# A six-stage decoder in Trainium2: key and value buffers for four sequences, division in place, loads in need order, and a table of priorities

### Which function is being tuned?

```python
x = x + L0_attn(_layernorm(x), q_heads, k_heads, v_heads, output_proj)     # 16 heads of 8, causal
x = x + L0_xattn(_layernorm(x), ctx, Wq, Wk, Wv, Wo, bo)                   # 8 heads of 64
x = x + L0_ffn(_layernorm(x), weight)                                      # ternary weight, rounded activations
x = x + L1_attn(_layernorm(x), Wqkv, Wout)                                 # 16 heads of 8, causal, clipped scores
x = x + L1_xattn(_layernorm(x), ctx, Q, K, V, O)                           # 16 heads of 64
x = x + L1_ffn(_layernorm(x), gate_w, gate_b, expert_w, expert_b)          # 8 experts, gates over 0.1
# cross attention; k and v depend on ctx alone, not on x
q, k, v = x @ Wq, context @ Wk, context @ Wv
out = softmax(q k^T) v @ Wo
```

### What does the change do?

Keys and values get four buffers in each cross attention (`AHEAD`), and a step k or v may run up to four sequences ahead. POOL divides in place: e and diff are one buffer, and so ex of sequence i+1 waits for the transposition t of sequence i. The wait of the scores for `diff_ready` of the sequence before stays in the program, but the plan no longer has it as a condition. The context and the inputs of sequences 0 to 3 are loaded before the rest, loads are issued in order of first need in finer groups, ACT takes an exponential ahead of its first step, and a table `FORWARD` of 100-odd numbers in nanoseconds is added to the priorities.

```diff
--- before.py
+++ after.py
@@ -29,6 +29,8 @@
 SHIFT = 7 * math.log(2.0)
 W_LOW, W_HIGH = math.exp(SHIFT - CLIP), math.exp(SHIFT + CLIP)
 X_BANKS, S_GROUPS = 4, 2
+AHEAD = dict(cross0=4, cross1=4)
+EARLY = 4
 
 
 class Step:
@@ -43,7 +45,7 @@
     def __init__(self, engine, weight, after, again, bank, until, parts, once):
         self.engine, self.weight, self.bank, self.parts, self.once = engine, weight, bank, parts, once
         self.until = () if until is None else (until,) if isinstance(until, str) else tuple(until)
-        self.after = list(after)
+        self.after = [(a, 0) if isinstance(a, str) else a for a in after]
         self.again = [(a, 1) if isinstance(a, str) else a for a in again]
 
 
@@ -66,7 +68,7 @@
         fill(f"{L}.xT", xT, [f"{L}.rd" if L == "ffn" else f"{L}.nm"], f"{L}.xTe", users)
         add(f"{L}.xTe", "ACT", 185, [f"{L}.xT"])
 
-    def self_attention(L, source, maxima, following, loads):
+    def self_attention(L, source, maxima, following, loads, loads_out):
         first = "s1" if maxima else "s2"
         norm(L, source, 115, [f"{L}.qk", f"{L}.v"])
         fill(f"{L}.qk", 460, [f"{L}.xTe", loads], f"{L}.qke", [f"{L}.{first}"], 5)
@@ -90,29 +92,29 @@
         add(f"{L}.at", "DVE", 1300, [f"{L}.pv"])
         fill(f"{L}.oT", 115, [f"{L}.at"], f"{L}.oTe", [f"{L}.y"])
         add(f"{L}.oTe", "ACT", 185, [f"{L}.oT"])
-        fill(f"{L}.y", 230, [f"{L}.oTe"], f"{L}.res", [(f"{following}.res", 2)])
+        fill(f"{L}.y", 230, [f"{L}.oTe", loads_out], f"{L}.res", [(f"{following}.res", 2)])
         add(f"{L}.res", "DVE", 850, [f"{L}.y"], [f"{following}.rs"])
 
     def keys_values(L, chunks, loads):
         for c in range(chunks):
-            fill(f"{L}.k.{c}", 900, [loads], f"{L}.ke.{c}", [f"{L}.s1.{c}"])
+            fill(f"{L}.k.{c}", 900, loads, f"{L}.ke.{c}", [(f"{L}.s1.{c}", AHEAD[L])])
             add(f"{L}.ke.{c}", "ACT", 505, [f"{L}.k.{c}"])
         for c in range(chunks):
-            fill(f"{L}.v.{c}", 870, [loads], f"{L}.ve.{c}", [f"{L}.pv.{c}"])
+            fill(f"{L}.v.{c}", 870, loads, f"{L}.ve.{c}", [(f"{L}.pv.{c}", AHEAD[L])])
             add(f"{L}.ve.{c}", "ACT", 505, [f"{L}.v.{c}"])
 
-    def cross_attention(L, source, chunks, following, biased, loads, user):
-        keys_values(L, chunks, loads)
+    def cross_attention(L, source, chunks, following, biased, loads_kv, loads, user):
+        keys_values(L, chunks, [*loads_kv, ("in.ctx", EARLY)])
         norm(L, source, 115, [f"{L}.q.{c}" for c in range(chunks)])
         for c in range(chunks):
-            fill(f"{L}.q.{c}", 900, [f"{L}.xTe"], f"{L}.qe.{c}", [f"{L}.s1.{c}"])
+            fill(f"{L}.q.{c}", 900, [f"{L}.xTe", loads], f"{L}.qe.{c}", [f"{L}.s1.{c}"])
             add(f"{L}.qe.{c}", "ACT", 505, [f"{L}.q.{c}"])
         for c in range(chunks):
-            add(f"{L}.s1.{c}", "PE", 1030, [f"{L}.qe.{c}", f"{L}.ke.{c}"], [f"{L}.nz.{c}"], "S", f"{L}.ex.{c}")
+            add(f"{L}.s1.{c}", "PE", 1030, [f"{L}.qe.{c}", f"{L}.ke.{c}"], (), "S", f"{L}.ex.{c}")
             add(f"{L}.mx.{c}", "DVE", 1230, [f"{L}.s1.{c}"])
-            add(f"{L}.ex.{c}", "ACT", 2200, [f"{L}.mx.{c}"])
+            add(f"{L}.ex.{c}", "ACT", 2200, [f"{L}.mx.{c}"], [f"{L}.t.{c}"])
             add(f"{L}.rc.{c}", "DVE", 1350, [f"{L}.ex.{c}"])
-            add(f"{L}.nz.{c}", "POOL", 1950, [f"{L}.rc.{c}"], [f"{L}.t.{c}"])
+            add(f"{L}.nz.{c}", "POOL", 1950, [f"{L}.rc.{c}"])
             add(f"{L}.t.{c}", "PE", 900, [f"{L}.nz.{c}"], (), "S", f"{L}.wT.{c}")
             add(f"{L}.wT.{c}", "ACT", 930, [f"{L}.t.{c}"], [f"{L}.pv.{c}"])
             fill(f"{L}.pv.{c}", 1000, [f"{L}.wT.{c}", f"{L}.ve.{c}"], f"{L}.oTe.{c}", [f"{L}.y"])
@@ -120,21 +122,21 @@
         fill(f"{L}.y", 900 * chunks, [f"{L}.oTe.{c}" for c in range(chunks)], f"{L}.res", [(user, 2)])
         add(f"{L}.res", "DVE", 850, [f"{L}.y", *biased], [f"{following}.rs"])
 
-    for name, weight in (("first", 4000), ("cross0", 5000), ("x", 4000), ("ctx", 4000), ("self1", 1500),
-                         ("cross1", 9000), ("moe", 3000)):
+    for name, weight in (("x0", 1000), ("first", 500), ("x1", 700), ("c0", 2500), ("more", 3000), ("kv1", 3500),
+                         ("x", 2600), ("ctx", 2600), ("self1", 900), ("cross1", 3500), ("moe", 1900)):
         add(f"in.{name}", "SP", weight, once=True)
-    add("self0.st", "DVE", 500, ["in.first"], ["self0.rs"])
-    self_attention("self0", "self0.st", True, "cross0", "in.first")
-    add("self0.bi", "POOL", 420, ["self0.res", "in.cross0"], [("cross0.res", 2)])
-    cross_attention("cross0", "self0.res", 1, "ffn", ["self0.bi"], "in.cross0", "ffn.res")
-    add("tern.abs", "DVE", 300, ["in.cross0"], once=True)
+    add("self0.st", "DVE", 500, ["in.x0", ("in.x1", 1), ("in.x", EARLY)], ["self0.rs"])
+    self_attention("self0", "self0.st", True, "cross0", "in.first", "in.more")
+    add("self0.bi", "POOL", 420, ["self0.res", "in.more"], [("cross0.res", 2)])
+    cross_attention("cross0", "self0.res", 1, "ffn", ["self0.bi"], ["in.c0"], "in.more", "ffn.res")
+    add("tern.abs", "DVE", 300, ["in.more"], once=True)
     fill("tern.sum", 200, ["tern.abs"], "tern.make", once=True)
     add("tern.make", "DVE", 1400, ["tern.sum"], once=True)
     norm("ffn", "cross0.res", 60, ["ffn.y"])
     fill("ffn.y", 60, ["ffn.xTe", "tern.make"], "ffn.res", [("self1.res", 2)])
     add("ffn.res", "DVE", 880, ["ffn.y"], ["self1.rs"])
-    self_attention("self1", "ffn.res", False, "cross1", "in.self1")
-    cross_attention("cross1", "self1.res", 2, "moe", [], "in.cross1", "moe.o")
+    self_attention("self1", "ffn.res", False, "cross1", "in.self1", "in.self1")
+    cross_attention("cross1", "self1.res", 2, "moe", [], ["in.c0", "in.kv1"], "in.cross1", "moe.o")
     norm("moe", "cross1.res", 115, ["moe.g", "moe.e"])
     fill("moe.g", 150, ["moe.xTe", "in.moe"], "moe.lg", ["moe.w"])
     add("moe.e", "PE", 1720, ["moe.xTe", "in.moe"], ["moe.sm"], "S", "moe.ml")
@@ -153,6 +155,34 @@
 LATENCY = dict(PE=230, DVE=150, ACT=180, POOL=90, SP=2000)
 SWITCH = 200
 LAG = 9500
+
+FORWARD = {
+    "self0.st": -13100, "self0.rs": -48600, "self0.nm": 6500, "self0.xT": 2900, "self0.xTe": -13100,
+    "self0.qk": -2700, "self0.qke": 4900, "self0.v": -8400, "self0.ve": -9400, "self0.vc": -71200,
+    "self0.s1": -7700, "self0.mx.0": 12900, "self0.t.0": 53600, "self0.ex.0": 27400, "self0.lo.0": -28900,
...
+    "moe.g": 23400, "moe.e": 3000, "moe.lg": -15900, "moe.ex": 34000, "moe.w": 111400, "moe.gTe": 13400,
+}
 BANKS = dict(X=X_BANKS, S=S_GROUPS)
 
 
@@ -176,7 +206,7 @@
         self.bank, self.turn = {}, {}
         tail = {}
         for name in reversed(list(steps)):
-            tail[name] = steps[name].weight + max((tail[m] for m in tail if name in steps[m].after), default=0)
+            tail[name] = steps[name].weight + max((tail[m] for m in tail if (name, 0) in steps[m].after), default=0)
         by_engine = {e: [n for n in steps if steps[n].engine == e] for e in LATENCY}
         at = dict.fromkeys(steps, 0)
         ended, idle = {}, dict.fromkeys(LATENCY, 0)
@@ -196,7 +226,7 @@
                 return False
             if s.bank and sum(since <= now for since in empty[s.bank].values()) < len(s.until):
                 return False
-            return all(done(i, a) for a in s.after) and all(done(i - n, a) for a, n in s.again)
+            return all(done(i, a) for a, first in s.after if i >= first) and all(done(i - n, a) for a, n in s.again)
 
         while left:
             for engine, names in by_engine.items():
@@ -205,7 +235,7 @@
                 ready = [n for n in names if can(n)]
                 if not ready:
                     continue
-                name = max(ready, key=lambda n: tail[n] - LAG * at[n])
+                name = ready[0] if engine == "SP" else max(ready, key=lambda n: tail[n] + FORWARD.get(n, 0) - LAG * at[n])
                 s, i = steps[name], at[name]
                 at[name] += 1
                 left -= 1
@@ -286,10 +316,10 @@
 class CrossAttention(Attention):
     def __init__(self, nc, ctx, name, heads):
         Attention.__init__(self, nc, ctx, name, heads, heads // UNIT, XD, heads // UNIT, True)
-        self.v = self.sb("v", [P, heads, XD])
-        self.kT = self.sb("kT", [P, heads // 2, P])
+        self.v = [self.sb(f"v{b}", [P, heads, XD]) for b in range(AHEAD[name])]
+        self.kT = [self.sb(f"kT{b}", [P, heads // 2, P]) for b in range(AHEAD[name])]
         self.qT = self.sb("qT", [P, heads // 2, P])
-        self.e = [self.sb(f"e{u}", [P, UN]) for u in range(self.units)]
+        self.e = self.diff
         self.e_sum = self.sb("e_sum", [P, self.units, UNIT])
         self.e_rec = self.sb("e_rec", [P, self.units, UNIT])
         self.max_ready = [self.sem(f"max_ready{u}") for u in range(self.units)]
@@ -367,6 +397,7 @@
         shift = sb("shift", [P, 1])
         minus_half = sb("minus_half", [P, 1])
         eps = sb("eps", [P, 1])
+        table = sb("table", [P, 1])
```

(85 more changed lines are left out.)

### What did one profiled run look like?

The page is one execution under the profiler, slowest core; times in us unless marked ns, Lnnn a source line. Parts: engine busy times, 40 slices in busy tenths (PEclk is TensorE's granted clock), DMA queues, the critical chain, the costliest instruction groups (busy, mean ns, idle before and its releaser), DMA issues.

```text
span 619.3 us, 15587 instructions
## 1 busy us (share of the span) xinstructions
PE 536.3 (87%) x5299; PEld 420.4 (68%) x5314; DVE 426.4 (69%) x888; ACT 439.0 (71%) x1169; POOL 408.5 (66%) x566
## 2 busy tenths in 40 slices
PE   1877788898898989898999999899999998989983
PEld 0554557776676777686777777687877776768651
DVE  0555758768689767877787886877777867574542
ACT  1545676896786778688786778787887887857650
POOL 3445567679486874867776878768775767575533
PEclk9998989999899999999999999999999999979997
DMA  8300000000000000000000000000000000000000
GB/s 274 147 1 2 1 1 2 3 1 2 2 2 7 2 6 1 2 7 1 6 2 5 4 5 1 6 3 6 2 1 7 2 6 2 6 6 1 6 5 10
DMA packets 5838, 8.55 MB, mean 14 GB/s; under 512 B 896, under 2 KB 4352, under 8 KB 5760
## 3 DMA queue, kind: packets, MB, share of 16 engines
q1 hardware_dynamic: 5760, 7.55, 3.6%
HBM read 6.50 MB, written 1.05 MB: 12 GB/s over the span
## 4 chain that ended last, share of the span: by engine, by line
PE 43%; issue 15%; POOL 15%; POOLq 10%; ACT 8%; DVE 7%; DVEq 1%; ACTq 0%
PE X L918 7%; PE S L968 7%; POOL w_low_self L546 6%; POOL diff_cross L553 5%; PE S L956 4%; PE X L1003 4%; PE S L943 4%; PE X L994 4%; PE X L1047 3%; PE S L1082 3%; POOLq L520 3%; ACT e_cross L623 2%; PE S L929 2%; POOLq L563 2%; POOLq L537 2%
## 5 line engine op out<-in xcount | busy, mean ns | idle before, releaser
L546 POOL TENSOR_TENSOR w_low_self<-w_self 128x1024 f16<-128x1024 f32 x64 | 129.9, 2040 | 49.3 <-ACT w_self L614 40.4
L623 ACT ACTIVATE e_cross<-S,row_max_cross 128x128 f32<-128x128 f32 x384 | 103.7, 419 | 6.0 <-DVE row_max_cross L740 6.0
L553 POOL TENSOR_TENSOR diff_cross<-e_cross,e_rec_cross 128x1024 f32<-128x1024 f32 x48 | 91.9, 1918 | 15.9 <-DVE e_rec_cross L749 15.6
L740 DVE TENSOR_REDUCE row_max_cross<-S 128x8 f32<-128x1024 f32 x48 | 57.3, 1218 | 35.9 <-PE S L956 35.8
L747 DVE TENSOR_REDUCE e_sum_cross<-e_cross 128x8 f32<-128x1024 f32 x48 | 58.4, 1216 | 17.2 <-ACT e_cross L623 17.1
L968 PE MATMUL S<-ident,diff_cross 128*128 128x128 f32 x384 | 52.3, 281 | 12.7 <-ACT e_cross L623 6.0
L632 ACT ACTIVATE w_cross<-S 128x1024 f32<-128x1024 f32 x48 | 50.7, 1056 | 11.5 <-PE S L968 9.4
L968 PEld LDWEIGHTS S<-ident,diff_cross 128*128 128x128 f32 x384 | 44.0, 145 | 16.7 <-ACT e_cross L623 7.1
L956 PE MATMUL S<-kT_cross,qT_cross 64*128 64x128 f32 x768 | 53.3, 286 | 2.1 <-ACT w_self L614 1.3
L994 PE MATMUL X<-w_cross,v_cross 128*64 128x128 f32 x768 | 51.2, 280 | 4.2 <-ACT v_cross L590 2.6
L956 PEld LDWEIGHTS S<-kT_cross,qT_cross 64*128 64x128 f32 x768 | 46.9, 192 | 11.2 <-issue 7.9
(11 more groups left out here) (159 smaller groups left out, 1350.5 us busy)
## 6 DMA issues: line engine op xcount, KB each, us to landing
out_dram<-x_moe SPq DMA_DIRECT2D x16, 64.0 KB, 1.5
x_all<-in_x SPq DMA_DIRECT2D x1, 960.0 KB, 7.2
cT_all<-in_ctx SPq DMA_DIRECT2D x1, 960.0 KB, 9.2
e_k<-in_e_k SPq DMA_DIRECT2D x1, 512.0 KB, 7.6
e_v<-in_e_v SPq DMA_DIRECT2D x1, 512.0 KB, 8.2
e_q<-in_e_q SPq DMA_DIRECT2D x1, 512.0 KB, 9.0
e_o<-in_e_o SPq DMA_DIRECT2D x1, 512.0 KB, 10.4
m_w<-in_m_w SPq DMA_DIRECT2D x1, 512.0 KB, 8.9
```

The lines of the kernel that those rows point to most:

```text
L546: pool.tensor_tensor(L.w_low[u][:], L.w[u][:], halves(L.w[u][:]), ALU.subtract)\
L553: pool.tensor_tensor(L.diff[u][:].rearrange("p (h k) -> p h k", h=UNIT), L.e[u][:].rearrange("p (h k) -> p h k", h=UNIT), L.e_rec[:, u, :] ...
L623: last = act.activation(L.e[u][:, P * p:P * (p + 1)], S_[:, P * p:P * (p + 1)], ACT.Exp, bias=L.row_max[:, u, p:p + 1])
L740: dve.tensor_reduce(L.row_max[:, u, :], group(i, turn)[:].rearrange("p (h k) -> p h k", h=UNIT), AX_X, ALU.max, negate=True).then_inc(L.ma ...
```

### How fast was the old version?

| what | value |
|---|---|
| median of 3 runs | 623.97 us (621.42 to 626.67) |
| the profiled execution: its time, its span | 621.14 us, 619.3 us |
| busy PE, DVE, ACT, POOL | 536.3 us (87%), 426.4 (69%), 439.0 (71%), 408.5 (66%) |
| weight load of PE (overlaps PE) | 420.4 us (68%) |
| mean granted TensorE clock | 0.977 |
| chain that ended last, by engine | PE 43%, issue 15%, POOL 15%, POOL's queue 10%, ACT 8%, DVE 7% |
| DMA | 8.55 MB, nearly all in the first 31 us |

### What did the forecast say?

TensorE was taken to bound the kernel, with about 536.3 us busy as floor; idle time won was 5 (start) + 8 (first 110 us) + 8 (middle) + 2 (end) = 23 us, so 624 less 23 = 601 us, range 586 to 615.

### Faster or slower?

Change in run time: -5.7%.

The change takes 588.95 us (median of 4 runs, 587.97 to 589.81) against 625.02 us for the kernel before on the same chip: ratio 0.943, 95% interval 0.9382 to 0.9478, 36 us less. The profiled execution took 587.97 us, its span is 586.3 us. The profiled execution of the kernel before was its fastest (621.14 us, against a median of 625.02), so the two spans differ by 33.0 us, 3 less than the medians.

The account below looks back on a forecast made before the run.

Parts of the forecast that it names:

- TensorE bounds the kernel and its busy time is the floor: Whole span of 619.3 us: TensorE busy 536.3, idle 83.0; no matmul is removed, so only idle time can be won.
- The start, 5 us: First 15 us or so: early exponential hides the 1.28 us table load, earlier loads fill a 4.84 us wait; about 5 us.
- Keys and values ahead fill the first 110 us, 8 us: Gaps up to 110 us: keys and values of three sequences ahead, 18 us of work needing no x, win 8 us.
- The middle, a quarter to a third of its idle time, 8 us: Some 450 us idle at 6 to 7 in 100: deeper buffers and other priorities save a quarter to a third, 8 us.
- The end, 2 us: Last 14.3 us, 9.6 idle in a serial chain through one sequence's experts: better order brings perhaps 2 us.
- The strongest way to the other side: Scores planned before a division PE awaits, priorities missing real durations: 1 us more wait per sequence, about 630 us; slower 0.07.
- Division in place costs little: Per sequence: exponentials, sums, division and transposition of one unit take some 8 us of 38, so dividing in place costs little.

### Why was the prediction right in its direction and range, and too small in the middle?

The forecast was 601 us, with 586 to 615 as the range; the change took 589.0 us. The main cause of the outcome is less idle time of TensorE: 83.0 us before, 49.2 after, at the same busy time (536.3 and 537.1 us). Four buffers for keys and values and the table of priorities bring it about together, by a better order of the steps; the earlier loads and the earlier load of ACT's exponential table add the start. Taken one after another on the chip: loads, early exponential and division in place, with one buffer and no table of priorities, took 616.0 us against 624.3 for the kernel before; four buffers then 599.9; the table of priorities then 589.0 (with 625.0 for the kernel before beside it). That is 8, 16 and 11 us. The shares belong to this sequence of additions: on the kernel before a table of its own gave 10 us with nothing else changed.

- **TensorE bounds the kernel and its busy time is the floor.** Right for this change: busy time moved by 0.8 us, the span by 33.0. It is no floor for every order, as the last section shows.
- **The start, 5 us.** Right. Idle time of the first 15 us fell from 12.9 to 7.6 us. The first matmul moved from 8.44 to 7.16 us, by the 1.28 us of the table load; the load order gave 2.0 us of idle time (with the old order put back alone, PE was busy for 5.40 us of the first 15, not 7.39, and the kernel took 591.6 us, not 589.0). The other 2.0 us no run isolates, but they need neither the extra buffers nor the table of priorities: with one buffer and no table the first 15 us had 7.6 us idle as well. In the kernel before, ACT's first activation started 0.02 us after the table load ended (7.80 and 7.78 us). The trace agrees with the Trainium skill's "ScalarE: Activation LUTs", section "What ACT_TABLE_LOAD costs", on the load itself, which it puts at about 1,283 ns. It adds about 1,380 ns of drain for every switch to a different set; here the first matmul came earlier by the load alone, so at a first use no drain was gained back.
- **Keys and values ahead fill the first 110 us, 8 us.** Right, if a little small. From 15 to 155 us idle time fell from 24.9 to 15.0 us, and by the forecast's own stretch, 15 to 110 us, from 20.1 to 9.3. It is the buffers', with the orders that they permit: without the table of priorities 15 to 155 us had 14.9 us idle with four of them, 18.6 with three, 25.3 with one.
- **The middle, a quarter to a third of its idle time, 8 us.** This is the step that failed, in its size. From 155 to 415 us idle time fell from 21.1 to 3.0 us, by 18.1 us; from 215 to 415 us PE idled for less than 1 us. By the forecast's own stretch, from 110 us to the last 14.3, it fell from 40.5 to 23.1 us, by 17.4. Both factors of the term were too small: it took 450 us at 6 to 7 idle in 100, some 29 us, where there were 40.5, and a quarter to a third of it, where 43% went. The forecast thus let most of the middle's idle time stand. From 155 to 415 us it was nearly all a matter of order: from 215 us on in that stretch no other engine is over 85.3% busy, and keys and values are (33.0 + 32.4 + 18.3 + 16.7) / 16 = 6.3 us of PE a sequence that depend on no x. The chip showed that both parts are needed. With four buffers and no table 13.7 us stayed idle there; PE had 97.1 us of the 100 before 315 us and 93.6 of the 100 after, and the last keys of cross0 were made 5 us ahead of their queries, against 61 us with the table. With a table alone, on the kernel before, 10.3 us stayed. Both together leave 3.0. That the lead of the keys is what fills the gaps is argued and not isolated, and a lead is not enough: with every number of the table taken times 0.75 it was 147 us, and 31.6 us stayed idle; with another fitted table and four buffers 11.1 us stayed, at 592.2 us in all.
- **The end, 2 us.** Too much. From 415 us on 24.1 us were idle before and 23.6 after; in the last 14.3 us, 9.6 and 9.3. The last sequence's path through the experts is serial: from its normalisation on ACT to the sum on POOL it ran from 607.16 to 616.93 us before and from 574.97 to 583.85 after.
- **The strongest way to the other side**, scores issued before a division that PE still waits for, and fitted priorities that miss the real durations, about 630 us. (Its own terms, 16 us of waits against the 5 and 8 won, give 627.) Both halves of it exist, but not in the change. In it PE never idles ahead of the scores of a cross attention for the division (0.8 us in all, ended by ACT). With every number of the table taken times 0.75 it did, 5.7 us once, and the kernel took 665.9 us, slower than before by 6.7%. And orders fitted to estimated durations do miss: the kernel before with a fitted table took 615.1 us, where the scheduler's end led to expect 597.
- **Division in place costs little.** Right as far as the runs go. No run changes it alone, but with one buffer and no table of priorities, where PE's order is that of the kernel before but for 8 of 721 steps at the start, it came with the early loads, and together they took 8.3 us off, 5.3 of them in the first 15 us. In the change ACT idled for 18.5 us ahead of the exponentials, 18.4 of it put down to the row maxima, nothing to the transposition that division in place makes it wait for. What it does give is room: the second buffer of each unit, e, took 12 KB of each partition, and three more buffers of keys and values take 36 KB.

The sum of the prediction was 23 us (5 + 8 + 8 + 2), the measured gain 36. Of the difference the middle gave 10, the stretch from 15 to 155 us 2, and the choice of the profiled executions 3 (the spans differ by 33.0 us only); the end took 1.5 back and the busy time 0.8.

That buffers act as slack at run time was a rival and fell: at an unchanged order, three buffers in place of one left the kernel before with its table at 615.5 us, against 615.1. That order alone decides was the other, and it held in part. The span was 33 to 39 us over the scheduler's end in six orders, but 54 in one and 64 in another. The 64 is explained in the main: PE's busy time was 31 us longer than in the change, of which the granted clock (a mean of 0.943, against 0.978) accounts for 25 at most, by an estimate from the time at its lower level; the rest is open. The 54 is not explained: its busy time exceeds the scheduler's PE steps by the same 46 us as in the kernel before, so all of it is idle time. Its scheduler's end had 1.0 us of idle PE from 155 to 415 us, the chip 10.3, of which 8.9 are 15 short waits that the list of waits names, none over 1.6 us. That its order has no lead of keys and values to absorb small errors of the estimates is likely, but was only argued.

### What carries over to other kernels?

Where a busiest engine idles for a few per cent in many short waits, ask how much work it has that depends on nothing recent, and whether the order keeps that work for the whole run: buffers only permit a lead, and the priorities must ration it (with buffers alone, 315 to 415 us ran as before). Then measure, since a kept lead didn't save the order with three quarters of each priority. Count three buffers and four separately in a list-scheduled program, as a rule of priority can turn one more buffer into nothing or into 18 us. Compare an offline schedule with the chip in several orders before trusting it for one.

### What did the runs show that was not expected?

- An order can go with slower work of the engine itself: the same 5314 matmuls kept PE busy for 534.8 to 568.2 us. With the table times 0.75 a mean granted clock of 0.943 (0.88 over the last 251 us) went with 568.2 us, with three buffers and no table 0.965 with 546.6, in the change 0.978 with 537.1. Ahead of the stretches at a lower clock PE had idled more: 45.3 us of the last 251, against 23.6 of the last 171 in the change. Idle time in total does not tell it, as the kernel before idled for 83.0 us at 0.977, and the kernel with three buffers for 71.5 at 0.965.
- The same program moves with the clock too: single executions of the kernel before had spans of 618.4 us at a mean clock of 0.976 and of 625.3 at 0.957.
- Small changes of priorities move the time by more than the whole change: 0.75 times the table gives 77 us over the change.
- A static order from a scheduler with constant latencies hit the spans of two very different programs with the same error of 35.4 us, and missed two others by 19 and 29 us more. That the two errors agree to a tenth is luck: over the executions of the kernel before its error ran from 34.5 to 41.4 us.
